# Register loads of a routed feed-forward layer: one value a load with a check, or four a load without

## The diff under test

The expert numbers are loaded four at a time on SyncE, TensorE and VectorE, the row addresses four at a time on SyncE, and the ends of the experts four at a time on SyncE (experts 0 to 3) and ScalarE (4 to 7); before, SyncE had the even experts and ScalarE the odd ones. The loaded values stay in registers until their tile comes. The check of bounds while running is left out.

```diff
+    LOADS = 4
...
-        def expert(eng, t):
-            return eng.value_load(t.pick(eidx)[0:1], min_val=0, max_val=E - 1)
+        def load(engine, table, lo, hi, top):
+            _, values = nc.values_load_multi_w_load_instructions(
+                table[0:1, lo:hi], engines=[engine], min_val=0, max_val=top,
+                skip_runtime_bounds_check_because="whole numbers of at least 0, clamped from above where they are made")
+            return dict(zip(range(lo, hi), values))
+
+        def experts(engine, lo):
+            return load(engine, eidx, lo, min(lo + LOADS, ST), E - 1)
...
-        def pad(eng, experts):
-            for e in experts:
-                end = eng.value_load(ends[0:1, e:e + 1], min_val=e * CAP, max_val=(e + 1) * CAP - P)
+        def pad(eng, engine, lo, hi):
+            for e, end in load(engine, ends, lo, hi, E * CAP - P).items():
                 eng.dma_start(xs_dram[bass.ds(end, P), :], fill[:, :]).then_inc(s["pads"], 16)
...
-            pad(sp, range(0, E, 2))
+            pad(sp, mybir.EngineType.SP, 0, E // 2)
+            w1_of, row_of = {}, {}
             def w1_next(t):
-                e = expert(sp, t)
+                if t.slot(LOADS) == 0:
+                    w1_of.update(experts(mybir.EngineType.SP, t.k))
+                e = w1_of.pop(t.k)
...
             def rows_in(t):
                 q = t.slot(XR)
-                row = sp.value_load(t.pick(rows_at)[0:1], min_val=0, max_val=E * CAP)
+                if t.slot(LOADS) == 0:
+                    row_of.update(load(mybir.EngineType.SP, rows_at, t.k, min(t.k + LOADS, ST), E * CAP))
+                row = row_of.pop(t.k)
...
-            pad(act, range(1, E, 2))
+            pad(act, mybir.EngineType.Activation, E // 2, E)
...
                     up(n)
-                    kept[n.k] = expert(pe, n)
+                    if n.slot(LOADS) == 0:
+                        kept.update(experts(mybir.EngineType.PE, n.k))
...
-                if n := tile(t, 0):
-                    kept[n.k] = expert(dve, n)
+                if (n := tile(t, 0)) and n.slot(LOADS) == 0:
+                    kept.update(experts(mybir.EngineType.DVE, n.k))
```

## The program it belongs to

```python
x = x + _layernorm(attention(_layernorm(x)))            # x: 16 x 256 x 128
f = _layernorm(x).reshape(-1, 128)
assign = jnp.argmax(f @ centroids.T, axis=1)            # one of E = 8 experts
alpha = sigmoid(affinity to the chosen expert)
h = relu(_layernorm(f, ln_g[e], ln_b[e]) @ w1[e].T + b1[e])   # F = 512, e = assign
y = f + h @ w2[e].T + b2[e]
x = x + _layernorm(alpha * y + (1 - alpha) * f)
```

## Where the time went without the edit

| | |
|---|---|
| three runs | 455.62, 449.07, 454.79 us; median 454.79 us |
| the profiled execution | 450.13 us, span 448.2 us |
| mean granted TensorE clock | 0.922 of full speed |
| busy over the span | TensorE 77%, VectorE 75%, ScalarE 55%, GpSimd 54% |
| stretch 360 to 380 us | TensorE 18.64, VectorE 17.51, ScalarE 14.72, GpSimd 13.40 us of 20; DMA share 0.68 |
| stretch 400 to 420 us | TensorE 18.68, VectorE 17.71, ScalarE 15.41, GpSimd 13.50 us of 20; DMA share 0.67 |

### One profiled run, no edit

The page is one execution under the profiler, slowest core; times in us unless marked ns, Lnnn a source line. Parts: engine busy times, 40 slices in busy tenths (PEclk is TensorE's granted clock), DMA queues, the critical chain, the costliest instruction groups (busy, mean ns, idle before and its releaser), DMA issues.

```text
span 448.2 us, 11647 instructions
## 1 busy us (share of the span) xinstructions
PE 342.9 (77%) x3642; PEld 272.2 (61%) x3642; DVE 338.2 (75%) x1215; ACT 244.3 (55%) x574; POOL 242.7 (54%) x337
## 2 busy tenths in 40 slices
PE   2358798798898897898798967987307799899960
PEld 1136576576676675676576755754206788788860
DVE  7848786777988986988958949676452788888980
ACT  2204466567576575577566644564105577777750
POOL 3913255444566566476556555566540366666773
PEclk9998999999999998999989969898556999999995
DMA  7661854744553552553633627020044566666710
GB/s 208 110 103 45 142 88 78 100 86 84 76 92 75 77 102 49 86 94 65 91 81 47 102 58 97 14 84 16 19 118 106 135 172 168 158 168 171 191 55 6
DMA packets 34684, 42.81 MB, mean 96 GB/s; under 512 B 5465, under 2 KB 25053, under 8 KB 33088
## 3 DMA queue, kind: packets, MB, share of 16 engines
q1 hardware_dynamic: 31744, 37.43, 43.1%
q0 software_dynamic: 2304, 4.37, 3.0%
q10 hardware_dynamic: 576, 0.27, 0.2%
HBM read 30.59 MB, written 11.66 MB: 94 GB/s over the span
## 4 chain that ended last, share of the span: by engine, by line
PE 38%; DMA 26%; DVE 11%; SPq 9%; issue 7%; POOL 6%; ACT 1%; POOLq 0%; DVEq 0%
DMA aug<-nmT 20%; PE ST L838 5%; PE O L859 4%; PE S L825 4%; DVE nmf L1100 3%; PE S L1006 3%; PE S L818 2%; PE S L815 2%; SPq L377 2%; PE S L820 2%; SPq L373 2%; PE MB L1019 2%; PE ST L847 2%; DMA aug<-qk_parts 2%; PE O L1019 2%
## 5 line engine op out<-in xcount | busy, mean ns | idle before, releaser
L1100 DVE TENSOR_REDUCE nmf<-S 128x2 f32<-128x512 f32 (+1 forms) x192 | 129.9, 682 | 51.9 <-PE S L818 24.8
L431 POOL TENSOR_SCALAR_AFFINE_SELECT p<-p 128x512 f32<-128x512 f32 x64 | 40.8, 638 | 81.3 <-ACT p L598 81.1
L598 ACT ACTIVATE p<-ST 128x1024 f32<-128x1024 f32 x64 | 65.4, 1021 | 23.1 <-PE ST L838 22.4
L838 PE MATMUL ST<-aug 128*128 128x256 bf16 x256 | 40.1, 281 | 28.4 <-DMA aug<-nmT 28.4
L825 PE MATMUL S<-aug 126*128 126x128 bf16 x512 | 51.7, 225 | 0.0
L461 POOL DMA_INDIRECT xs_rows<-pay,pos x32 | 33.0, 1033 | 28.8 <-DVE pos L1259 25.0
L529 POOL DMA_INDIRECT out_x<-vaug,x_all x39 | 40.8, 1045 | 7.9 <-issue 6.3
L435 POOL TENSOR_SCALAR_AFFINE_SELECT p<-p 128x512 f32<-128x512 f32 x64 | 41.4, 647 | 6.3 <-ACT p L602 3.4
L539 POOL TENSOR_TENSOR rsz<-vez,mhalf 128x1 f32<-128x1 f32 x39 | 22.1, 566 | 39.8 <-DVE vez L1452 39.7
L838 PEld LDWEIGHTS ST<-aug 128*128 128x128 bf16 x256 | 23.3, 99 | 33.4 <-DMA aug<-nmT 30.8
L825 PEld LDWEIGHTS S<-aug 126*128 126x128 bf16 x512 | 41.2, 101 | 2.5
(11 more groups left out here) (163 smaller groups left out, 867.5 us busy)
## 6 DMA issues: line engine op xcount, KB each, us to landing
w1s<-in_w1x SPq DMA_DIRECT2D x39, 259.0 KB
qk_parts<-qkp SPq DMA_DIRECT2D x16, 384.0 KB, 2.8
aug<-qk_parts SPq DMA_DIRECT2D x32, 192.0 KB
aug<-qk_parts SPq DMA_DIRECT2D x32, 128.0 KB
x_all<-xs_rows SPq DMA_DIRECT2D x39, 67.0 KB, 2.5
aug<-qk_parts SPq DMA_DIRECT2D x32, 64.0 KB
w_tab<-in_w2t SPq DMA_DIRECT2D x8, 256.0 KB, 6.5
out_x<-vaug,x_all POOLq DMA_INDIRECT x39, 3.1
```

The costliest lines, as they stand in the source:

```text
L431: g.affine_select(out=v, in_=v, compare_op=ALU.is_ge, fill=0.0, base=0, pattern=[[0, 4], [1, P]], channel_multiplier=-1).then_inc(s["sel0" ...
L598: a.activation(p0[:, gr % 2], ST0[:, :, :], ACT.Exp, scale=SCALE).then_inc(s["exp0"], 1)
L838: last = mm(ST0[:, j], kaug[:, p, h, 0:P], qaug[:, p, h], start=True, stop=True)
L1100: v.tensor_reduce(dst, S[:, n % 2].rearrange("p (j n) -> p j n", j=k), op=ALU.max, axis=AX_X, negate=True).then_inc(s["red"], 1)
```

## Expected

SyncE's queue was taken to pace the 39 expert tiles, then VectorE. Terms of 4.4 us for paced tiles and 1 and 2 us for the first were put at 6 to 7 us of 454.8: 448 us, range 443 to 453.5.

## Timing with the edit

Change in run time: -3.6%.

The changed kernel takes 436.12 us (median of four, 431.73 to 439.08), the kernel before 453.63 us beside it (median of four, 449.07 to 455.62). The ratio is 0.9638, 95% interval 0.9579 to 0.9698: 3.0 to 4.2% faster. Medians here are of all executions of a kernel, while ratios and intervals leave out its slow ones (over 1.5% above its fastest), so a ratio isn't the quotient of two medians. The forecast was 448 us with a range from 443 us; the direction was right and the gain was more than twice the one forecast.

What follows compares the result with a forecast made beforehand.

Steps and rivals of the forecast that it cites:

- What bounds the tiles before: Expert half, 39 tiles: SyncE's queue issuing transfers is serial work and sets the pace, weights of successive tiles 2.26 us apart.
- 1.1 us a tile for SyncE afterwards: Expert tiles: with three of four loads and every check gone, SyncE needs about 1.1 us and leaves the critical path.
- the next limit: Expert tiles: pace passes to VectorE, 2.21 us before and 2.1 us after; about 0.13 us over 34 tiles, 4.4 us.
- The first tiles: Start of the expert half: tiles start about 1 us sooner and wait less for weights, 2 us more.
- The sum: Whole kernel: paced tiles and first tiles together save 6 to 7 us of 454.8; attention and the end stay.
- The way to the other side: Expert tiles: four-value loads hold up TensorE and VectorE 0.5 us every fourth tile; gain used up, 455 us or little over.

## Review

### Why the prediction was wrong in its size

**What bounds the tiles before: right.** The forecast said that the queue of SyncE, which issues the transfers of weights and rows, was serial work and set the pace of the 39 expert tiles, and that the change would take it off the path. Before, weights were issued every 2.25 us where nothing delayed them (404.50 to 406.75 us), each transfer costing a register load, its check and an issue. With the new loads on SyncE and ScalarE alone, the kernel took 434.65 us beside 448.98 us, and the time from the first tile to the last was 76.8 us against 88.9 us; with the new loads on TensorE and VectorE alone it was 87.3 us. The forecast's 1.1 us a tile for SyncE afterwards was near: on that queue two steps without a load took 0.52 and 0.57 us (369.01 to 369.53, 371.28 to 371.85 us). This is the main cause of the measured outcome: **the register loads and bounds checks on SyncE's queue set the pace of the expert half, and with the checks gone a tile takes 2.0 us instead of 2.3**, 13.3 us in all from the step that computes the ends of the experts' rows to the end of the kernel (120.8 to 107.5 us).

**Which part of the change did it: the check.** With single-value loads but no check the kernel took 434.98 us beside 448.98 us, and the tiles took 75.7 us against 75.9 us with both parts of the change. SyncE then needed 1.69 us a tile. With loads of four but the check kept, nearly nothing was gained (449.05 us). The Trainium skill, in "Perfetto Trace Analysis", section "What 'DMA-bound' means", describes one kind of DMA-bound kernel, in which the issuing engine's sequencer is the limit, as a track solid with DMA slices, and names large descriptors as what matters. Here SyncE was the limit with DMA slices of 0.68 us in 2.25. Register instructions took 1.0 us by their rows, and gaps between instructions the rest; the busy times leave both out. The transfers were as large after the change as before, so their size was not what mattered.

**The step that failed: the next limit was mis-sized.** The forecast took VectorE's spacing of 2.21 us, with no idle time shown, for the engine's own need, and estimated 2.1 us a tile after the change, a saving of 0.13 us over 34 tiles, 4.4 us. (From its step of 2.26 us to 2.1 us would be 0.16 us and 5.4 us.) Measured: from the fifth tile on, the pace went from 78.4 / 34 = 2.31 us (354.15 us to the last matmul at 432.6) to 67.8 / 34 = 1.99 us (353.55 to 421.3), which is 10.6 us. Both ends of the difference were off. The pace before was 2.31 us and not 2.26: the forecast took the spacing of two weight transfers for that of all, but the 23 steps from 347.15 to 402.24 us average 2.40 us, and among them some issues took 0.73 us or more instead of 0.34. And VectorE can repeat in 1.96 us, with its own load and check still in every tile: its instructions overlap. Before, the addition of the bias started 0.26 us after the start of the variance step, which takes 0.21 us (373.94 to 374.20 us); with SyncE freed alone it started 0.13 us after it. A gap of 0.10 us in that timeline (371.89 to 371.99 us) is printed without an idle note, so a row without a note can still be a row that waited. The limits that the tiles now meet lie close together: TensorE at 1.90 us, VectorE at 1.96 to 2.03 us, and GpSimd, whose power (0.57 us) and scatter (1.16 us) with 0.19 us between them repeated every 1.96 us (372.04 to 374.00 us) in the run with SyncE's loads changed alone. Which of the three sets the 1.99 us is not shown.

**The first tiles: right, within a microsecond.** The forecast gave 1 us for an earlier start and 2 us for fewer waits on weights. The start came 0.3 us sooner (16.0 against 16.3 us); what SyncE saved it partly spent waiting for the padding to land, 1.6 us against 0.6 us before. The first four tile steps fell from 10.5 us to 8.1 us.

**The sum.** 0.3 + 2.3 + 10.6 = 13.2 us against the 6 to 7 us forecast, whose own terms, 4.4, 1 and 2 us, add up to 7.4 us. The medians differ by 17.5 us, beside an interval of 13.7 to 19.1 us (3.0 to 4.2% of 453.63). The part above 13.3 us was not found in the expert half, and its cause stays open. The attention half has the same code, and the point at which it ends varied from 321.3 to 332.0 us over the profiled executions of all kernels; between the profiled executions of the two kernels it was 2.0 us later after the change (327.4 and 329.4 us). With SyncE's side alone the medians differed by 14.3 us.

**The way to the other side: did not come with this change, but its mechanism is real.** The forecast's route to 455 us was that loads of four hold up TensorE and VectorE every fourth tile. Without the check they don't: with loads of four on TensorE and VectorE and SyncE as before, the part from the ends of the experts on took 119.3 us against 120.8. With the check put back on the loads of four, the kernel took 449.05 us, no faster than the kernel before (ratio 0.996, interval 0.9879 to 1.0041). Put back on TensorE and VectorE alone it cost 8.4 us of the expert half, put back on SyncE and the padding alone 4.7 us, each by one profiled execution. VectorE stood for 0.76 to 1.11 us while its queue worked through four checks, nine times.

### What to carry to other kernels

Count the register work of the queue that issues the transfers, instruction by instruction and from the start of one issue to the next: an engine that the page never shows as busy can set the pace of a stage. To size what comes after such a limit is lifted, don't take the spacing of an engine's instructions in a stage that something else paces; take the smallest spacing between each pair of consecutive instructions, over the whole stage, and add those up. For VectorE's eight instructions of a tile in the kernel before, that is 0.19 + 0.52 + 0.20 + 0.13 + 0.31 + 0.26 + 0.11 + 0.21 = 1.93 us, close to the 1.96 us that it took once SyncE was freed. And prove values in range where they are made rather than check them on each load: if checks must stay, keep them off the issuing queue that sets the pace, and leave them one in each tile on a compute engine, which hid them here, rather than four in a row.

### What the runs showed that was not expected

- A check costs more than its rows. On SyncE the register operation (0.15 us) and the assertion (0.02 us) sum to 0.17 us, but leaving them out saved 0.28 us a value: with one value a load SyncE's step for a tile of two loads fell from 2.25 to 1.69 us.
- A load of four values costs nearly what a load of one does: 0.30 us against 0.27 on SyncE, 0.34 against 0.30 on VectorE. Grouping should have been the large saving by that, and was none, because without the checks SyncE's 1.69 us a tile was already below the next limit.
- The same checks are free or dear by where they stand. One a tile, the loads and checks of TensorE and VectorE together cost under 2 us over 39 tiles (107.9 against 107.5 us with SyncE's change in place, 120.8 against 119.3 us without it). Four checks in a row every fourth tile cost them 8.4 us. The Trainium skill, "Perfetto Trace Analysis", section "DVE / Act Engine Instruction", has VectorE's sequencer push an instruction to a wait queue and go on to the next. That the register work hides when it is short and shows when it is long agrees with that here: 0 against 1.07 us of standstill.
- An average can hide a limit. With the checks of loads of four put back on SyncE and the padding alone, SyncE needed 1.8 us a tile, less than TensorE's 1.90, and still the tiles took 79.4 us instead of 75.9: in every four tiles it had two steps in a row of 1.9 us from one issue to the next, and ScalarE waited 14.7 us for weights instead of 8.1.
